# A fused sort and FFN pipeline: the token variance's root, the normalisation and the FFN of a pair placed 75 to 125 half ticks later

**Trace summary.** How to read it: one execution, slowest core, us unless ns; L and a number is a source line. 1 busy time by engine, 2 the same in 40 slices (tenths; PEclk the granted TensorE clock), 3 DMA queues, 4 the chain that set the end, 5 groups by cost and what they waited for, 6 DMA issues and landing times. The chain is left out here.

```text
span 26770.2 us, 618952 instructions
## 1 busy us (share of the span) xinstructions
PE 23117.1 (86%) x255055; PEld 10538.0 (39%) x255216; DVE 23909.3 (89%) x21685; ACT 20302.0 (76%) x26859; POOL 3689.5 (14%) x1536
## 2 busy tenths in 40 slices
PE   2679899999999999999999999999999999973583
PEld 2443333343333333343333433333333433333583
DVE  8884999999999999999999999999999999996625
ACT  1668788888888888888888888888888888865810
POOL 0004899920000000000000000000000000004700
PEclk6899999999999999999999999999999999996655
DMA  2000000000000000000000000000000000001104
GB/s 90 17 15 5 6 8 7 8 8 7 7 13 7 7 7 7 7 7 7 13 7 7 8 7 7 7 7 14 8 6 7 8 7 7 7 7 17 18 10 154
DMA packets 410216, 383.48 MB, mean 14 GB/s; under 512 B 185732, under 2 KB 367504, under 8 KB 405712
## 3 DMA queue, kind: packets, MB, share of 16 engines
q1 hardware_dynamic: 323362, 295.61, 3.5%
q0 software_dynamic: 49024, 10.52, 0.5%
q10 hardware_dynamic: 35120, 38.02, 0.4%
HBM read 188.29 MB, written 155.66 MB: 13 GB/s over the span
## 5 line engine op out<-in xcount | busy, mean ns | idle before, releaser
L1809 ACT ACTIVATE z<-psum 128x1024 f32<-128x1024 f32 x11286 | 11307.9, 1052 | 1179.0 <-PE psum L1555 1162.3
L1555 PE MATMUL psum<-z,net 32*32 32x512 f32 (+2 forms) x142272 | 10885.4, 601 | 1004.3 <-ACT z L1809 885.0
L1716 DVE TENSOR_TENSOR arena<-arena 128x1024 f32<-128x1024 f32 (+9 forms) x4906 | 10079.8, 2055 | 630.6 <-ACT arena L1805 627.4
L1717 DVE TENSOR_TENSOR arena<-arena 128x1024 f32<-128x1024 f32 (+9 forms) x4906 | 10089.7, 2057 | 0.0
L1555 PE MATMUL psum<-cst,net 32*32 32x512 f32 (+2 forms) x70720 | 6654.5, 601 | 97.2 <-ACT cst L1809 48.8
L1809 ACT ACTIVATE cst<-psum 128x1024 f32<-128x1024 f32 x5610 | 5925.9, 1056 | 77.8 <-PE psum L1555 62.3
L1555 PEld LDWEIGHTS psum<-z,net 32*32 32x32 f32 (+2 forms) x142272 | 2790.9, 112 | 7031.5 <-issue 6888.2
L2066 POOL DMA_INDIRECT arena<-table_d,arena x752 | 774.7, 1030 | 19043.1 <-DVE arena L1990 18835.8
L1555 PEld LDWEIGHTS psum<-cst,net 32*32 32x32 f32 (+2 forms) x70720 | 1696.9, 112 | 3502.7 <-issue 3308.6
L1896 POOL DMA_INDIRECT sorted_d<-word_s,place_s x768 | 2907.6, 3786 | 247.5 <-issue 231.9
L1549 PE MATMUL psum<-rows,arena 128*128 128x256 f32 x8192 | 1920.4, 388 | 93.9 <-issue 43.2
(11 more groups left out here) (251 smaller groups left out, 13069.9 us busy)
## 6 DMA issues: line engine op xcount, KB each, us to landing
y_d<-ys SPq DMA_DIRECT2D x256, 256.0 KB
arena<-y_d SPq DMA_DIRECT2D x64, 1024.0 KB, 5.6
arena<-in_x SPq DMA_DIRECT2D x34, 512.0 KB, 5.1
x<-in_x SPq DMA_DIRECT2D x65, 256.0 KB, 2.7
xnt_d<-arena SPq DMA_DIRECT2D x32, 512.0 KB, 3.1
hk_d<-arena SPq DMA_DIRECT2D x32, 512.0 KB, 4.3
arena<-hk_d SPq DMA_DIRECT2D x4, 4096.0 KB, 13.6
x_d<-x SPq DMA_DIRECT2D x64, 256.0 KB, 3.2
```

The costliest lines, as they stand in the source:

```text
L1555: last = nc.tensor.matmul(bank[to:to + width, to_bank, :], b.net[rr, first:first + width], flat[rr, chunk * BANK:(chunk + 1) * BANK], star ...
L1716: nc.vector.tensor_tensor(hi_out, hi_in, lo_in, ALU.max)
L1717: return nc.vector.tensor_tensor(lo_out, hi_in, lo_in, ALU.min)
L1809: last = nc.scalar.activation(flat, bank, ACT.Abs)
```

**Old kernel.**

| | us |
|---|---|
| median of 3 runs | 26773.1 |
| lowest, highest | 26745.54, 26775.32 |
| the profiled execution | 26771.9 |
| its span | 26770.2 |
| busy: TensorE, VectorE, ScalarE, GpSimd | 23117.1, 23909.3, 20302.0, 3689.5 |

**Task.**

```
x = x + conv(ln_c(x))       # corr = x x^T / 256 over the 4096 tokens of an image;
                            # each row sorted descending, 256 of its ranks kept
t = tokens(x)
t = t + ffn(ln_t(t))        # ln_t: (t - mean) / sqrt(var + 1e-5), per token
# ffn: a graph attention over 1048576 edges scores 4 experts for each token,
# the two best get softmax weights, and
# out = sum over e of g[e] * (gelu(x @ W1[e] + b1[e]) @ W2[e] + b2[e])
```

**Patch.** Five edits in `pool_rows` and in the plan ahead of it. The deviation stands 105 half ticks behind the last copy of the following pair, not 30; the turn at least 215, not 90. The normalisation stands behind stage 14 of the following sort, not 9. SyncE's due times for the store and the load of x2 are tied to the same two numbers. And the number of bodies that run in plain code ahead of the loop is worked out from the tables, with a wait for the weights ahead of TensorE's loop. With the new numbers `pieces` places the deviations at half ticks 750, 980 and 1297, the first turns at 875, 1118 and 1430 and the last pieces at 1112, 1424 and 1667: the FFN is 108 half ticks later for all three pairs.

```diff
-DEV_AFTER, TURN_AFTER = 30, 90
+DEV_AFTER, TURN_AFTER = 105, 215
...
-    ADD_AT, NORM_AT = 1, 9
+    ADD_AT, NORM_AT = 1, 14
     STEPS = 8
+    FIRST_BODIES = max(back for table in (ON_PE, ON_ACT) for x in table.values() for _, back, _ in x)
+    assert FIRST_BODIES <= 2
...
-                due.append((start + last_wires(r + 1) + 15, store_x2, (i,)))
-                due.append((start + last_wires(r + 1) + 70, load_x2, (i,)))
+                due.append((start + last_wires(r + 1) + DEV_AFTER, store_x2, (i,)))
+                due.append((start + last_wires(r + 1) + TURN_AFTER, load_x2, (i,)))
...
-            half_ticks(0)
-            with pe.Fori(1, BODIES) as n:
+            for body in range(FIRST_BODIES):
+                half_ticks(body)
+            pe.wait_ge(weight_in, 32 * EXPERTS)
+            with pe.Fori(FIRST_BODIES, BODIES) as n:
                 half_ticks(n)
...
-            half_ticks(0)
-            with act.Fori(1, BODIES) as n:
+            for body in range(FIRST_BODIES):
+                half_ticks(body)
+            with act.Fori(FIRST_BODIES, BODIES) as n:
                 half_ticks(n)
```

**Outcome.** Run time went down by 2.9%.

The changed kernel takes 26004.6 us (median of 4 runs, 25979.5 to 26009.3), the one before 26774.2 us in the same comparison: a ratio of 0.971, 95% interval 0.970 to 0.973. That is 770 us less; 816 were forecast. The profiled execution is the fastest of the four, 25979.5 us.

The account below looks back on a forecast made before the run. VectorE and TensorE wait for each other in turn, through ScalarE's stall in one pair of three. Removing it gains 20 x 40 + 16 = 816 us: 26771.9 - 816 = 25956, range 25920 to 26050 (8 in 10).

Parts of the forecast that it names:

- The stall: ScalarE's wait at the deviation for VectorE's variance, one pair in three: removing it gains 40 us per three pairs.
- The upper bound: High bound per stall: 398.6 - 356.2 = 42.4 us, two stretches of 317 half ticks with and without a stall.
- The low bound of 37.5: Low gain per stall: ScalarE's wait of 38.74 us less a table load of 1.28 now spent inside it.
- VectorE's pace: VectorE's sorts, three pairs back to back: 3 x 328.5 = 985.5 us, capping the gain at 41.3 per cycle.
- the network at 986.8: Network's time for three pairs after the change: the old cycle of 1026.8 us less 40, about level with VectorE.
- The tail: What comes after the sort of pair 63 starts: 2798.5 us, left unchanged.
- The wait for `fresh`: No-change rival, 26772 us, chance 0.03: the stall reappears, for instance at reuse of `fresh`, 94 half ticks behind the copy.
- The table loads: ScalarE's table loads: their number stays, as all three deviations still fall inside another pair's Gelu activations.
- Normalisation: VectorE's normalisation moved behind stage 14: a late root costs 0 to 1.3 us of otherwise idle time, so nothing.
- turn: TensorE's FFN turn, 108 half ticks later, still precedes VectorE's overwrite of `pooled` with 46 us to spare: nothing.
- SyncE's queue: Later x2 store and x load cost nothing, over 150 us free; slower rival: 26970 us, chance 0.03.
- The granted clock: TensorE's clock in the steady part, a sign to check: it rises to 1.00.

Follow-up runs that it names:

- the yardstick: The changed kernel run once more with nothing altered, as the comparison for the next three runs: 25993 us, ratio 0.971 against the kernel before.

**Why the prediction was right, and where not.**

The direction, the range and the mechanism held: ScalarE's wait for the variance tied the two engines together, all 21 places are gone, and VectorE and the network are nearly level behind it. That the forecast for three pairs came within 1.3 us is in part luck, as two errors cancel. By its steps:

- *The stall was taken at 40 us; it was 42.3* (1026.5 - 984.2). The upper bound from the earlier trace rows, 42.4, was the right reading: the difference of two stretches of equal half ticks holds the wait and the slow stretch after it (a table load is in both). Going below that difference left out a part of the cost that the rows showed whole. The low bound of 37.5 also took the table load off a wait that does not hold it: the load starts at 8214.41, and 1.28 and 38.76 us later is 8254.45, the start of the activation.
- *VectorE's pace was taken at 985.5; it is 988.1.* This is the term that failed. Its working was 3 x 328.5, the one sort that ran back to back. The smaller error: the three kinds differ, and the one behind it takes 329.0 (8576.24 - 8237.16 - 9.93 = 329.15 already stood in the earlier trace rows); together they take 985.9. The larger: the jump of VectorE's loop, 2.0 to 2.2 us in three pairs, was put at nothing. It lay hidden inside an idle time of 27 us, where none of the rows showed it. An engine about to become the bound has also what its waits cover.
- *So the bound was named wrong.* The sum had the network at 986.8 with VectorE 1.3 us faster; in fact the network makes 984.2 and VectorE is 3.9 us slower. The stall taken too small and VectorE taken too fast work against each other, so the forecast for three pairs was only 1.3 us short. The sort of pair 63 starts at 23195.7, 776 us earlier than before and 40 later than forecast: from pair 1 to pair 63 VectorE took 20423.2 us where the forecast left 20388.5, and pair 1 started 5.4 us later (2772.5 against 2767.1), which an engine that is the bound does not get back.
- *The tail was left at 2798.5 us*; it took 2782.1 in this execution, 2800.6 in the next. Of the 30.5 us by which that next execution was longer, 18.6 are there and 15.0 between pairs 1 and 63, and the start gave 3.1 back. The median lies 25 us above the profiled run: 40 - 16 + 25 is the 49 us of the miss.
- *The wait for `fresh`* was given as a rival's sign. It came (68.1 us in 17 ms, the lateness held at 99 us where about 95 was worked out) and costs nothing, since it only keeps the faster engine from running ahead: 4.0 us for three pairs, as much as the network's 984.2 lacks to 988.1.
- *The table loads were said to stay; 20 and 19 were added.* The places of the deviations among the Gelus do not change, but body 0 now ends behind a square root and the other bodies behind a Gelu, and the loop gets a load at its head. No time was lost by it: three pairs take the 988.8 us of the yardstick without these loads too.
- *Normalisation, turn, SyncE's queue at nothing* were right, in the sense that they cost nothing. What the single edits showed beyond that: each is needed as cover. The deviation alone gives 218 us of 770, all but the move of the FFN and of SyncE's due times 194, the normalisation alone nothing, and the normalisation left behind loses 82.
- *The granted clock* rose from 0.98 to 0.99 or 1.00, VectorE to 99.5%, TensorE to 97% as forecast.

By the Trainium skill (Runtime: NRT & Kernel Launch, "Instruction fetch mechanics") a taken branch to a target outside the fetched window stalls for the fetch, which is one reason why kernels prefer full unrolling where they can. The traces agree as far as VectorE loses 2.0 us at the jump of each pass; what fills these 2.0 us they do not show. On unrolling the one run that bears on it goes the other way: the body in plain code took 47 us more than in the loop.

**What to carry to other kernels.**

Where two engines feed each other and both are 90% busy, write down the pace of each alone for one period, from rows without waits, and add to the engine that will be the bound what now hides in its idle time (here, a loop's jump). Move a waiting instruction back only with all that hangs on it; the first dependent left in place takes the wait over. Once an engine is the bound from the start, a delay that it meets early is paid at the end (38.5 us of waiting in one run here, 34 in another).

**What was not expected of the hardware.**

- VectorE loses about 2.0 us at the jump back over a loop body of about a thousand instructions (2.0 to 2.6 in the changed kernel from pair 7 on, 1.7 to 2.2 with the loop one pair later), whatever the pair behind it.
- A stall of the network costs about 4 us (3.6 to 5.2) beside its own length, at 8 us as at 39.
- The same 864 half ticks in plain code, executed once, took 1031 us and as the first pass of a loop 984; TensorE showed 21.0 us of idle for nothing in 20 places against 3.5 in 4. The cause is open.
